# Attention on Trainium2: the sum of each head's exponentials split between GpSimd and VectorE

## What was changed

GpSimd adds the columns 38 to 75 of each head's exponentials to the columns 0 to 37, and then the 77th column to the first, into a new buffer of 128 x 16 x 38. VectorE sums 38 columns of that buffer instead of 77 of the exponentials, and waits for GpSimd's second addition instead of for ScalarE. The buffer is single, so that an addition waits for the total before it. A semaphore that was unused gives its place to the new one.

```diff
+    fold = sb("fold", [P, TT * HG, KEYS // 2])
...
+        def fold_exps(b, g):
+
+            if exists(b):
+                p = prob[:, g, :, :].rearrange("p t (h k) -> p (t h) k", k=KEYS)
+                n = KEYS // 2
+                pool.wait_ge(exp_done, b * KT + (g + 1))
+                wait(pool, totalled, b * KT + g)
+                nc.gpsimd.tensor_tensor(fold[:, :, :], p[:, :, 0:n], p[:, :, n:2 * n], ALU.add).then_inc(folded, 1)
+                pool.wait_ge(folded, b * (2 * KT) + (2 * g + 1))
+                nc.gpsimd.tensor_tensor(fold[:, :, 0:1], fold[:, :, 0:1], p[:, :, 2 * n:KEYS], ALU.add).then_inc(folded, 1)
...
             head.finish_ln(pool, 1)
+            fold_exps(0, 0)
             norm(0, 0)
+            fold_exps(0, 1)
 
         def body(b, par):
             norm(b, 1)
             lo_scaled(b - 1)
             add_bo(pool, b - 1, 0)
+            fold_exps(b, 2)
             norm(b, 2)
             add_bo(pool, b - 1, 1)
+            fold_exps(b, 3)
             norm(b, 3)
...
             float_codes(b)
+            fold_exps(b + 1, 0)
             norm(b + 1, 0)
             scale_codes(b)
             add_bo(pool, b - 1, 3)
             lo_codes(b)
+            fold_exps(b + 1, 1)
...
         def totals(b, g):
             if exists(b):
-                dve.wait_ge(exp_done, b * KT + (g + 1))
-                nc.vector.tensor_reduce(total[:, g, :], by_head(g), AX.X, ALU.add).then_inc(totalled, 1)
+                dve.wait_ge(folded, b * (2 * KT) + (2 * g + 2))
+                nc.vector.tensor_reduce(total[:, g, :], fold[:, :, :], AX.X, ALU.add).then_inc(totalled, 1)
                 dve.wait_ge(totalled, b * KT + (g + 1))
                 nc.vector.reciprocal(inv[:, g, :], total[:, g, :]).then_inc(inverted, 1)
```

More of the change, by code:

```diff
@@ L503, in attention @@
     exp_done, totalled, inverted, normed = (sem(n) for n in ("exp_done", "totalled", "inverted", "normed"))
-    codes_in, made_kept, zero_set, any_set = (sem(n) for n in ("codes_in", "made_kept", "zero_set", "any_set"))
+    codes_in, made_kept, zero_set, folded = (sem(n) for n in ("codes_in", "made_kept", "zero_set", "folded"))
     code_f, code_hi, code_lo, lo_summed = (sem(n) for n in ("code_f", "code_hi", "code_lo", "lo_summed"))
```

## The computation

```python
x = x + xattn(layernorm(x), ctx, ctx, mask)
x = x + ffn(layernorm(x))

def xattn(query, key_in, value, mask):
    q = split_heads(query @ w_q.T + b_q)      # 16 heads, 32 channels each
    k = split_heads(key_in @ w_k.T + b_k)
    v = split_heads(value @ w_v.T + b_v)
    scores = einsum('bhqd,bhkd->bhqk', q, k) / sqrt(32)
    scores = where(mask == 0, -1e9, scores)
    attn = softmax(scores, axis=-1)           # over 77 keys
    out = einsum('bhqk,bhkd->bhqd', attn, v)
    return merge_heads(out) @ w_out.T + b_out
```

## Baseline

| what | value |
|---|---|
| median of 3 runs | 1956.33 us |
| the profiled execution | 1955.66 us |
| span of its core | 1953.9 us |
| granted TensorE clock over the span | 0.991 |
| 100 to 850 us (attention): PE busy | 702.41 us of 750 |
| DVE busy there | 624.36 us |
| ACT busy there | 529.05 us |
| POOL busy there | 333.82 us |
| DVE total L903 in the chain that ended last | 2% of the span |

### Profiler output for the unedited kernel

The page is one execution under the profiler, slowest core; times in us unless marked ns, Lnnn a source line. Parts: engine busy times, 40 slices in busy tenths (PEclk is TensorE's granted clock), DMA queues, the critical chain, the costliest instruction groups (busy, mean ns, idle before and its releaser), DMA issues.

```text
span 1953.9 us, 34183 instructions
## 1 busy us (share of the span) xinstructions
PE 1869.4 (96%) x9081; PEld 1529.8 (78%) x9081; DVE 1617.2 (83%) x2359; ACT 1425.9 (73%) x2952; POOL 1207.5 (62%) x1019
## 2 busy tenths in 40 slices
PE   7778999999999999989999999999999999999998
PEld 7667878888888888867888788778787887887786
DVE  5478888888888888748888888888888888888887
ACT  5277777777777677648778777877787787778775
POOL 2034444444444444448778777877787787778776
PEclk9889999999999999999999999999999999999999
DMA  7423333343433432357110110011011101100100
GB/s 278 148 56 99 115 115 114 119 122 123 132 120 119 114 118 89 122 181 296 44 44 1 45 44 22 22 43 43 1 43 44 44 1 44 43 22 22 44 22 22
DMA packets 140328, 158.30 MB, mean 81 GB/s; under 512 B 72928, under 2 KB 85472, under 8 KB 138160
## 3 DMA queue, kind: packets, MB, share of 16 engines
q1 hardware_dynamic: 124848, 130.85, 21.1%
q10 hardware_dynamic: 15360, 26.22, 3.9%
HBM read 96.61 MB, written 60.42 MB: 80 GB/s over the span
## 4 chain that ended last, share of the span: by engine, by line
PE 72%; DVE 10%; ACT 6%; issue 5%; POOL 1%; DMA 1%; ACTq 0%; DVEq 0%; POOLq 0%
PE score L1682 11%; PE score L1685 10%; PE work L1051 9%; PE work L1697 8%; PE tbank L1712 5%; PE tbank L1715 5%; PE work L1006 5%; PE work L1087 5%; PE work L1715 3%; PE work L1712 3%; PE tbank L1073 3%; DVE total L903 2%; DVE y L1586 2%; ACT prob L734 2%; DVE pT L868 2%
## 5 line engine op out<-in xcount | busy, mean ns | idle before, releaser
L1586 DVE SCALAR_TENSOR_TENSOR y<-score,s_col,y 128x512 f32<-128x512 f32 x768 | 575.3, 749 | 141.2 <-ACT y L1493 99.0
L1446 POOL TENSOR_TENSOR z_sum<-z_sum,z_part 128x512 f32<-128x512 f32 x320 | 411.5, 1299 | 46.6 <-ACT z_part L1510 44.1
L1434 POOL TENSOR_TENSOR a<-y,a 128x512 fp32r<-128x512 f32 x256 | 332.1, 1297 | 173.9 <-ACT y L1502 161.6
L1682 PE MATMUL score<-hT,w 128*128 128x512 f32 x1024 | 408.0, 398 | 3.8 <-issue 0.9
L1685 PE MATMUL score<-hT,w 128*128 128x512 f32 x1024 | 399.8, 390 | 0.0
L623 POOL TENSOR_TENSOR prob<-prob,inv 128x1232 f32<-128x1232 f32 x64 | 144.2, 2253 | 345.6 <-DVE inv L905 345.6
L1510 ACT ACTIVATE z_part<-tbank,s_col 128x512 f32<-128x512 f32 x320 | 211.0, 688 | 118.8 <-PE tbank L1715 110.6
L734 ACT ACTIVATE prob<-prob,neg_peak 128x77 f32<-128x77 f32 x1024 | 275.2, 356 | 2.2 <-DVE neg_peak L897 2.2
L1682 PEld LDWEIGHTS score<-hT,w 128*128 128x128 f32 x1024 | 192.0, 188 | 77.1 <-DVE y L1586 25.6
L1493 ACT ACTIVATE y<-score,b_col,s_col 128x512 f32<-128x512 f32 x256 | 198.4, 775 | 40.3 <-PE score L1685 23.7
L1697 PE MATMUL work<-a,w 128*128 128x512 f32 x768 | 219.0, 393 | 1.8 <-POOL a L1434 1.7
(11 more groups left out here) (113 smaller groups left out, 3340.4 us busy)
## 6 DMA issues: line engine op xcount, KB each, us to landing
x_sb<-in_x SPq DMA_DIRECT2D x16, 1024.0 KB, 5.9
res<-in_x SPq DMA_DIRECT2D x64, 256.0 KB, 3.3
w_kept_dram<-made ACTq DMA_DIRECT2D x16, 1024.0 KB, 5.6
x_kept_dram<-res SPq DMA_DIRECT2D x64, 256.0 KB, 2.0
x<-x_kept_dram SPq DMA_DIRECT2D x16, 1024.0 KB, 5.1
out_x<-x SPq DMA_DIRECT2D x64, 256.0 KB, 2.4
w<-w_kept_dram SPq DMA_DIRECT2D x16, 576.0 KB, 12.3
codes<-in_fc_q ACTq DMA_DIRECT2D x32, 256.0 KB, 6.0
```

The source lines that it names most:

```text
L1434: nc.gpsimd.tensor_tensor(a[:, f % 2, LO, :], y[:, f % 2, :], a[:, f % 2, HI, :].bitcast(F32), ALU.subtract).then_inc(a_lo, 1)
L1446: nc.gpsimd.tensor_tensor(z_sum[:, c + 1, :], z_sum[:, c + 1, :], z_part[part_of(f, c)][:, :], ALU.add).then_inc(z_added, 1)
L1586: nc.vector.scalar_tensor_tensor(out=y[:, f % 2, :], in0=g_bank[:, k, :], scalar=s1_col[:, k, f:f + 1], in1=y[:, f % 2, :], op0=ALU.mult, ...
L1682: nc.tensor.matmul(g_bank[:, k, :], w[f][:, hi], hT[par][:, HI, k, :], start=True, stop=False)
```

## Forecast, written ahead of the run

It took TensorE, busy 702 of 750 us in attention, to bound the kernel: VectorE's delay adds 3.75 us of waits a sequence, nearly 16 sequences, 58 us. It wrote 1956 + 56 = 2012 us, between 1990 and 2032.

## Timing with the edit

The kernel now needs 3.0% more time.

The changed kernel takes 2016.24 us (median of four, 2014.85 to 2017.39) against 1956.49 us before: 1.0302 times as long, 95% interval 1.029 to 1.0314, or 59.8 us more.

What follows compares the result with a forecast made beforehand.

Steps and rivals of the forecast that it cites:

- That VectorE would be later although it does less: Attention, each head group: VectorE gets 0.65 us less work but is through 1.2 us later, 2.65 us for 1.44.
- the 608-column addition: GpSimd's main add between exponentials and total in each head group, put at 1.5 us.
- the small one: GpSimd's addition of the 77th key's column in each head group, put at 0.2 us.
- the hand-overs: Passing work between engines on the new path through GpSimd, put at 0.15 us a head group.
- the sum of half the columns: VectorE's total over 608 columns, put at 0.8 us by half the present one and a fixed part.
- That GpSimd would reach each addition in time: GpSimd, under half busy in attention, reaches each fold before its exponentials end; its other work lies in idle stretches.
- its four places: TensorE's waits at 405.28, 414.33, 426.65 and 434.88 in one 47 us sequence, growing 1.2, 0.85, 0.5 and 1.2 us.
- the third place: At 426.65 TensorE had already waited 0.72 us for ScalarE, leaving 0.5 us of VectorE's 1.2 us delay.
- the sum: TensorE's added waits: 3.75 us a sequence over nearly 16 sequences, 58 us, then added to 1956 as 56.
- That waits are the only cost: The whole forecast loss was TensorE's added waits in attention, 58 us; the feed-forward stage stays as it is.
- The way to the other side,: VectorE is the true limit, the wait falls into its idle time: some 40 us off, 1920 us; faster had chance 0.03.

## Looking back

### Why the prediction was right in outcome, and which steps missed

**The main cause.** Putting GpSimd between ScalarE's exponentials and VectorE's total makes VectorE stand still in its fixed order, and everything behind the total reaches TensorE later. The kernel went from 1956.5 to 2016.2 us. With the same GpSimd additions made but VectorE not waiting for them it took 1959.6 us; with VectorE waiting but its total moved behind other work of its own queue, 1954.4 us. So it is the wait at that place, and not GpSimd's load, that costs: of the load at most 3 us remain. The later place by itself, without the additions, cost 5 us, so it is not a gain of that place that hides the loss.

**That VectorE would be later although it does less** was right. The prediction said 1.2 us later a group (2.65 us for 1.44); measured from the end of the exponentials it is 2.52 us for 1.47, so 1.05 us. The term that was too large is the 608-column addition, 1.5 us forecast and 1.29 measured; the small one was put at 0.2 and took 0.25, the hand-overs at 0.15 and took 0.19, the sum of half the columns at 0.8 and took 0.79.

**That GpSimd would reach each addition in time** was right: from 120 to 900 us it waited for ScalarE before all 62 additions.

**That 3.75 us of waits a sequence would reach TensorE, 1.2, 0.85, 0.5 and 1.2 in its four places,** was too much. The four waits grew by 1.04, 0.62, 0.07 and 1.05 us, 2.8 in all, and a sequence at full clock went from 47.16 to 50.18 us, by 3.0. The largest miss is the third place, where TensorE waited 0.33 us for 0.26: more of VectorE's delay was taken up there than the 0.72 us that the sum allowed. TensorE's idle time rose by 42.6 us where the sum had 58 (it says 58 and then adds 56, a slip of 2 us).

**That waits are the only cost** was wrong, and it is the step that failed. TensorE's busy time rose by 18.5 us at the same 9081 products. In the changed kernel the longest wait of a sequence is 2.1 us; behind one of them the granted clock fell to the lower level and 12 products took 4.59 us where they take 3.04. Of the 12 sequences in the middle of the attention 7 had this, and they took 51.8 us in place of 50.2. That is some 10 us; the rest fell at the two ends of the attention, where the granted clock was lower too (0.86 from 100 to 200 us, against 0.92 before). With GpSimd's second addition left out the longest wait was 1.79 us, none of the 12 sequences lost the clock, and TensorE's busy time was back to 1873.2 us. With the wait for GpSimd kept and all 77 columns summed the longest wait was 2.7 us, and the clock fell behind it in 12 of 12. The Trainium skill, "TensorE: Matmul & The Clock Gate", section "What's actually happening", says that the gate is set by how busy the array has been recently; the counts of 0, 7 and 12 in 12, which rise with the wait, agree.

The forecast of 2012 us came as close as it did by luck in part: waits put 13 us too high (56 added, 42.6 measured) stood in for 18.5 us of busy time that the sum did not have. By the profile the loss is 42.6 and 18.5 us, together 61.

**The way to the other side,** that VectorE's busy time is the true limit and some 40 us come off, did not come (1956 less 40 is 1916, where the prediction says 1920). With 38 columns summed and no additions at all, so that the saving had no price, the kernel took 1936.8 us, only 20 us less.

How much a later total costs is not one price per microsecond. These five kernels have the total at the same place in VectorE's queue. The second column is the time from the end of the exponentials to the end of the total, read from one group of each time line; the others come from the profiles:

| kernel | to the total's end, us | TensorE idle, us | TensorE busy, us |
|---|---|---|---|
| 38 columns, no GpSimd | 0.82 | 67.3 | 1866.8 |
| before | 1.47 | 84.5 | 1869.4 |
| one addition, 38 columns (column 0 left out) | 2.19 | 109.3 | 1873.2 |
| changed | 2.52 | 127.1 | 1887.9 |
| two additions, 77 columns | 3.18 | 164.7 | 1895.8 |

In idle time one microsecond a group costs 26 us in the first step, 34 in the second, and 54 and 57 in the last two. If it reached TensorE in full in all 64 groups it would cost 64: one slack after another is used up. The busy time adds its part between the third row and the fourth, where the longest wait goes from 1.79 to 2.1 us.

What stays open: why the kernel with the unread additions is 3 us slower than before, and why the fall of the clock follows the same wait in some sequences and not in others. Behind a wait of 2.08 us at 385.54 us of the changed kernel the 12 products took 3.04 us. In the kernel without the additions and with the total moved later the longest waits were 1.98 and 2.06 us, and the clock fell behind 1 of 13; its busy time was 1868.9 us. So the length of one wait does not settle it.

### What to carry to other kernels

Before work is moved to an idle engine, ask whether the receiving engine becomes a link between two that were neighbours, and count hand-over plus its whole duration against what the old engine saves: here 1.70 us for 0.65. If the link is wanted, put the consumer later in its queue, behind work that doesn't need the result; that turned 60 us lost into 2 us won. Against the same order without them the additions won 8 us, but that order alone lost 5. And when waits of TensorE grow, look at its busy time as well as its idle time: here a step from 1.8 to 2.1 us in its longest wait came with 15 us more busy time.

### What the runs showed of the hardware that had not been expected

**The clock and a short wait.** In the middle of the attention each sequence has one longest wait of TensorE. The granted clock fell behind none of 12 such waits of 1.77 to 1.80 us, 1 of 13 of 1.98 to 2.06 us (another order in VectorE's queue), 7 of 12 of 2.07 to 2.12 us, and 12 of 12 of 2.73 to 2.78 us. The second kernel had TensorE busy for 1868.9 us, as before the change, and the third for 1887.9.

**VectorE held by GpSimd.** The bias of 308 columns takes 1.93 us in the kernel before, where it starts (400.91) while GpSimd's scaling runs (400.41 to 402.66), and ends 0.18 us behind it; with the total at its later place it starts when GpSimd is free and takes 0.31 us. The four-element addition to the variance goes the other way, 0.17 and then 1.42 us, since there it falls under a scaling. VectorE's reductions over 1232 elements took 1.42 to 1.44 us in both orders. The Trainium skill, "SBUF — State Buffer", section "SBUF: two separate sides", describes a port pair that VectorE and GpSimd lock for a whole instruction, the loser being blocked; these durations agree with it. Over the 16 sequences of the kernels without additions the bias took 26.4 and then 5.0 us, the addition to the variance 2.8 and then 20.4, so the move saves VectorE only 4 us on the two together.

**GpSimd's cost by shape.** Its addition of 608 elements in 16 pieces of 38 took 1.29 us, no more than that of 512 contiguous ones (1.31 us), so that scaling by the number of elements gave 0.2 us too much.
